# One block scale for the FP4 rounding, a map addition on GpSimd, and fewer rows split, in a fused attention and feed-forward kernel

**Profile.** How to read it: one execution, slowest core, us unless ns; L and a number is a source line. 1 busy time by engine, 2 the same in 40 slices (tenths; PEclk the granted TensorE clock), 3 DMA queues, 4 the chain that set the end, 5 groups by cost and what they waited for, 6 DMA issues and landing times.

```text
span 153.4 us, 2949 instructions; the slowest of 8 cores (149.3 to 153.4 us)
## 1 busy us (share of the span) xinstructions
PE 130.5 (85%) x934; PEld 74.9 (49%) x934; DVE 127.3 (83%) x264; ACT 99.1 (65%) x252; POOL 68.5 (45%) x87
## 2 busy tenths in 40 slices
PE   6859775999797898589976899889999998979991
PEld 6646554566554233133232234344565655547781
DVE  1362894899999999999999989998779999999911
ACT  1510655868588999987999989989852631453310
POOL 7993358802421365899880153232505433130300
PEclk9955697899999999959999999999999999999999
DMA  4760188599996752354002210200021000000111
GB/s 116 172 219 0 68 152 274 137 241 210 192 367 220 169 124 78 80 135 112 0 2 53 34 43 20 55 2 0 4 46 51 2 0 4 0 27 0 34 34 51
DMA packets 14677, 13.54 MB, mean 88 GB/s; under 512 B 2776, under 2 KB 13044, under 8 KB 14663
## 3 DMA queue, kind: packets, MB, share of 16 engines
q1 hardware_dynamic: 13713, 12.46, 32.4%
q10 hardware_dynamic: 950, 0.90, 2.2%
HBM read 9.72 MB, written 3.64 MB: 87 GB/s over the span
## 4 chain that ended last, share of the span: by engine, by line
PE 31%; DVE 26%; ACT 12%; issue 6%; DVEq 0%; ACTq 0%
PE ps L1144 11%; DVE neg_max L1286 11%; PE ps L1117 11%; ACT probs L852 9%; PE ps L1175 5%; PE ps L1103 3%; DVE steps_home L1229 2%; DVE scaled_home L1225 1%; DVE steps_home L1221 1%; DVE temp_home L1329 1%; ACT kv_parts L753 1%; PE ps L1157 1%; DVE temp_home L443 1%; DVE w_small L1205 1%; DVE h_small L1205 1%
## 5 line engine op out<-in xcount | busy, mean ns | idle before, releaser
L852 ACT ACTIVATE probs<-ps,neg_max 128x549 f32<-128x549 f32 x73 | 51.8, 719 | 8.7 <-DVE neg_max L1286 7.7
L1286 DVE TENSOR_REDUCE neg_max<-ps 128x1 f32<-128x549 f32 x73 | 49.7, 717 | 3.9 <-PE ps L1103 3.7
L1103 PE MATMUL ps<-v_stack,k_stack 128*128 128x275 bf16 (+3 forms) x132 | 23.2, 290 | 7.7 <-ACT probs L852 7.3
L1117 PE MATMUL ps<-probs,q_scaled 128*32 128x275 f32 (+6 forms) x340 | 25.6, 398 | 0.8 <-ACT kvq L753 0.4
L1144 PE MATMUL ps<-w_gate_up_t,x_home 128*128 128x352 f32 (+2 forms) x80 | 23.2, 467 | 1.4 <-ACT x_home L753 1.3
L1103 PEld LDWEIGHTS ps<-v_stack,k_stack 128*128 128x128 bf16 (+1 forms) x132 | 7.8, 100 | 24.6 <-ACT probs L852 21.0
L1144 PEld LDWEIGHTS ps<-w_gate_up_t,x_home 128*128 128x128 f32 (+2 forms) x80 | 12.2, 174 | 9.2 <-ACT x_home L753 2.3
L1117 PEld LDWEIGHTS ps<-probs,q_scaled 128*32 128x32 f32 (+1 forms) x340 | 8.9, 111 | 13.1 <-issue 9.5
L852 ACT ACTIVATION_READ_ACCUMULATOR probs<-ps,neg_max 128x1 f32 x73 | 14.9, 204 | 0.0
L987 PE MATMUL ps<-kvq_w_home,a_normed_t 128*128 128x256 f32 x48 | 14.6, 449 | 0.0
L1175 PE MATMUL ps<-w_down_t,kvq_w_home 128*128 128x256 f32 (+5 forms) x72 | 12.6, 348 | 0.3 <-DVE temp_home L1329 0.3
(11 more groups left out here) (119 smaller groups left out, 218.5 us busy)
## 6 DMA issues: line engine op xcount, KB each, us to landing
split_scratch<-kv_parts SPq DMA_DIRECT2D x4, 384.0 KB, 3.9
w_raw<-w_rows_dram SPq DMA_DIRECT2D x4, 352.0 KB, 7.1
v_stack<-split_scratch SPq DMA_DIRECT2D x18, 68.6 KB, 3.2
k_stack<-split_scratch SPq DMA_DIRECT2D x18, 68.6 KB, 2.7
h_rows<-txt_dram SPq DMA_DIRECT2D x7, 128.0 KB, 6.1
kvq_w_home<-wkvq_dram ACTq DMA_DIRECT2D x3, 256.0 KB, 7.5
tok_w_home<-tok_wt_dram SPq DMA_DIRECT2D x2, 384.0 KB, 5.7
w_raw<-down_rows_dram SPq DMA_DIRECT2D x2, 352.0 KB, 6.5
```

Source lines behind the costliest of these rows:

```text
L852: act.activation(pt[:, g % PROBS, :], unit_scores(g), ACT.Exp, bias=negmax[:, qi % 2, n:n + 1], accum_out=zsum[:, qi % 2, n:n + 1]).then_i ...
L1103: mm = pe.matmul(bank(2 * slot + f, rows, o, o + s1 - s0, base), weights, columns, start=True, stop=True)
L1117: mm = pe.matmul(bank(b, 32, 0, s1 - s0, 32 * e), qs[lo:lo + k, s, c, j, :], pt[lo:lo + k, slot_of(qi, u), s0:s1], start=(c == 0), stop=(c ...
L1286: dve.tensor_reduce(negmax[:, qi % 2, n:n + 1], unit_scores(g), AX_X, ALU.max, negate=True)\
```

**Old kernel.**

| | before |
|---|---|
| median of 3 runs | 154.8 us (154.64 to 154.93) |
| the profiled execution's own time | 155.53 us |
| its span (slowest core, core 0) | 153.4 us; the cores take 149.3 to 153.4 us |
| busy in the span | PE 85%, DVE 83%, ACT 65%, POOL 45% |
| chain of waits, by line | PE L1144 11%; DVE L1286 11%; PE L1117 11%; ACT L852 9% |

**Reference program.**

```python
h = tok(x)                                   # 37 tokens: cls row, 36 patches @ W + b, all + pos_embed
h = concat([h, txt], axis=1)                 # 37 + 512 = 549 rows of 256
h = h + attn(layernorm(h))                   # 16 heads of 16; scores 549 x 549 in each
h = h + ffn(layernorm(h))

def fp4_quant_dequant(x):                    # blocks of 16 along the last dimension
    scale = max(|xb|) / 6.0
    scale = maximum(scale, 1e-12)
    xn = xb / scale
    q = _GRID[searchsorted(_MID, |xn|)] * sign(xn) * scale

def ffn(x):
    gate, y = quant(x) @ quant(w_gate).T, quant(x) @ quant(w_up).T
    return quant(silu(gate) * y) @ quant(w_down).T
```

**Change tried.** Three parts. (1) A quantiser made two scales for each block: `amax/6` for scaling back, and the same times `SHRINK` (1 + 2^-21), whose reciprocal scales forward. Now one scale, with the factor in it, serves both; the factor is taken out later, by the scale operand of the Silu, by the floor of the hidden quantiser, and by a multiplication with `SHRINK**-4` in the last addition. (2) The 37x256 token rows were built by two additions from PSUM and a third that added the position map. Now GpSimd adds the two maps beforehand, and the two additions remain. (3) Of K/V tile 0, only rows 0 to 31 are split and stored as parts, and only rows 16 to 127 are stored unsplit. `score2` and the handler `load_v0` of the sync engine are defined, but no word of the schedule uses them.

```diff
-SIXTH, TINY = 1.0 / 6.0, 1e-12
+SIXTH, TINY = 1.0 / 6.0 * SHRINK, 1e-12 * SHRINK
 ...
-max.7 rest.3 tok_product>6 max.8 store_q.2 exp.7 w_quant.1 store_parts.2 ...
+max.7 rest.3 tok_product>6 max.8 store_q.2 exp.7 add_maps w_quant.1 store_parts.2 ...
 ...
+    FIRST, LATER = 16, 32
 ...
+        def wait_tokens(eng):
+            b, n = bank_of("tok_product")
+            eng.wait_ge(emptied[b], n + 1)
+        def split_rows(k):
+            return LATER if k == 0 else projected[k].rows
         def split_rest(eng, k):
-            m, s = projected[k].rows, k % 2
+            m, s = split_rows(k), k % 2
 ... (the same in split_low, split_high, split_middle, store_parts)
             def store_kv():
-                sp.dma_start(kv_s[:, t.first:t.first + t.rows, :]...,
-                             kvq[0:t.rows, 0, 0:2 * D]...)
+                sp.dma_start(kv_s[:, t.first + a:t.first + t.rows, :]...,
+                             kvq[a:t.rows, 0, 0:2 * D]...)        # a = FIRST
 ...
+            def add_maps():
+                pool.wait_ge(maps_at, 48)
+                pool.tensor_tensor(pmap, pmap, bmap, ALU.add).then_inc(maps_added, 1)
 ...
-                act.activation(h_silu[...], bank(b, m, 0, HALF_FF), ACT.Silu)
+                act.activation(h_silu[...], bank(b, m, 0, HALF_FF), ACT.Silu, scale=SHRINK**-2)
 ...
             def block_scale(q):
                 dve.wait_ge(q.done, Q_MAX)
-                dve.tensor_scalar(q.inverse, q.amax, SIXTH * SHRINK, TINY * SHRINK, ALU.mult, ALU.max)\
-                    .then_inc(q.done, 1)
-                dve.tensor_scalar(q.scale, q.amax, SIXTH, TINY, ALU.mult, ALU.max).then_inc(q.done, 1)
+                dve.tensor_scalar(q.scale, q.amax, SIXTH, q.least, ALU.mult, ALU.max).then_inc(q.done, 1)
             def block_inverse(q):
-                dve.reciprocal(q.inverse, q.inverse).then_inc(q.done, 1)
+                dve.reciprocal(q.inverse, q.scale).then_inc(q.done, 1)
 ...
             def add_tokens():
-                dve.wait_ge(maps_at, 48)
-                dve.tensor_tensor(rows[:, 0:P], bank(b, N_TOK, 0, P), bmap[:, 0:P], ALU.add)
-                dve.tensor_tensor(rows[:, P:D], bank(b, N_TOK, 0, P, P // 2), bmap[:, P:D], ALU.add)\
+                dve.wait_ge(maps_added, 1)
+                dve.tensor_tensor(rows[:, 0:P], bank(b, N_TOK, 0, P), pmap[:, 0:P], ALU.add)
+                dve.tensor_tensor(rows[:, P:D], bank(b, N_TOK, 0, P, P // 2), pmap[:, P:D], ALU.add)\
                     .then_inc(emptied[b], 1)
-                dve.wait_ge(emptied[b], n + 1)
-                dve.tensor_tensor(rows, rows, pmap, ALU.add).then_inc(tok_add, 1)
 ...
             def final(k):                     # both forms, the half-width one too
-                dve.tensor_tensor(c_out[0:m, k % 2, :], bank(b, m, 0, D), hall[0:m, k, :], ALU.add)
+                dve.scalar_tensor_tensor(c_out[0:m, k % 2, :], bank(b, m, 0, D), SHRINK**-4, hall[0:m, k, :],
+                                         ALU.mult, ALU.add)
```

More of the change, by code:

```diff
@@ L39 @@
 FEED = [(448, 101), (320, 128), (192, 128), (64, 128), (0, 64)]
-PIECES_OF = {128: [(0, 128)], 101: [(0, 96), (96, 101)], 64: [(0, 64)], 37: [(0, 32), (32, 37)]}
+PIECES_OF = {128: [(0, 128)], 32: [(0, 32)], 101: [(0, 96), (96, 101)], 64: [(0, 64)], 37: [(0, 32), (32, 37)]}
 TERMS_K = [0, 0, 0, 1, 1, 2]
@@ L50 @@
 LN_STATS, LN_MEAN, LN_EPS, LN_RSTD, LN_NORMED = range(1, 6)
-Q_MAX, Q_FLOOR, Q_SCALE, Q_INVERSE, Q_SCALED, Q_STEPS, Q_SUMMED, Q_ROUNDED, Q_DONE = range(1, 10)
+Q_MAX, Q_SCALE, Q_INVERSE, Q_SCALED, Q_STEPS, Q_SUMMED, Q_ROUNDED, Q_DONE = range(1, 9)
 Tile = namedtuple("Tile", "i rows first")
 Norm = namedtuple("Norm", "rows stats mean_var var_eps rstd out done")
-Quantiser = namedtuple("Quantiser", "values scaled steps amax inverse scale done floored")
+Quantiser = namedtuple("Quantiser", "values scaled steps amax inverse scale done floored least")
 SCHEDULE = """
@@ L72 @@
 w_add_d.1 middle.2 load_k.1 turn_q.0>7 high.3 low_d.2 score.7 move_q.0 w_take_d.1 score.8 take_q.2 score.9
-max.7 rest.3 tok_product>6 max.8 store_q.2 exp.7 w_quant.1 store_parts.2 max.9 exp.8 load_raw.3 score.10 add_tokens
+max.7 rest.3 tok_product>6 max.8 store_q.2 exp.7 add_maps w_quant.1 store_parts.2 max.9 exp.8 load_raw.3 score.10 add_tokens
 load_raw.4 exp.9 score.11 load_feed.3 a_stats.4 middle.3 turn_q.1>6 load_raw.5 invert.0.0 max.10 scale_q.0.0
@@ L165, in fusion_program @@
     QUARTERS = [(a, min(a + QUARTER, T)) for a in range(0, T, QUARTER)]
+    FIRST, LATER = 16, 32
+    assert first_row[0] * T >= (PROJECTED[0][0] + FIRST) * D and first_row[0] * T <= (PROJECTED[0][0] + LATER) * D
     def pairs(qi):
@@ L220, in fusion_program @@
             continue
-        if name == "score":
+        if name in ("score", "score2"):
             scored[args[0] % SLOTS] += 1
@@ L345, in fusion_program @@
         warmed = sem("warmed")
-        tok_add = sem("tok_add")
+        maps_added = sem("maps_added")
         a_done = sems("a_done", TILES)
@@ L397, in w_of @@
                              w_small[:, r, 0, :], w_small[:, r, 1, :], w_small[:, r, 2, :], w_done[r],
-                             floored("w", r))
+                             floored("w", r), TINY)
         def x_of(k):
@@ L403, in x_of @@
                              c_small[0:m, s, 0, :], c_small[0:m, s, 1, :], c_small[0:m, s, 2, :], x_done[k],
-                             floored("x", k))
+                             floored("x", k), TINY)
         def h_shape(k):
@@ L415, in h_of @@
                              h_small[0:m, s, 0, 0:b], h_small[0:m, s, 1, 0:b], h_small[0:m, s, 2, 0:b], h_done[k],
-                             floored("h", k))
+                             floored("h", k), TINY * SHRINK**2)
         def feed_parts(k):
@@ L507, in load_stack @@
             for k in needs[qi]:
-                queue.wait_ge(parts_stored[k], transfers(projected[k].rows))
+                queue.wait_ge(parts_stored[k], transfers(split_rows(k)))
             if qi >= 3:
@@ L557, in store_kv @@
             def store_kv():
-                t = projected[0]
+                t, a = projected[0], FIRST
                 for name in ("proj_k", "proj_v"):
@@ L561, in store_kv @@
                     sp.wait_ge(emptied[b], n + 1)
-                sp.dma_start(kv_s[:, t.first:t.first + t.rows, :].rearrange("x r c -> r x c"),
-                             kvq[0:t.rows, 0, 0:2 * D].rearrange("p (x c) -> p x c", x=2)).then_inc(kv0_stored, 16)
+                sp.dma_start(kv_s[:, t.first + a:t.first + t.rows, :].rearrange("x r c -> r x c"),
+                             kvq[a:t.rows, 0, 0:2 * D].rearrange("p (x c) -> p x c", x=2)).then_inc(kv0_stored, 16)
             def store_parts(k):
@@ L567, in store_parts @@
                 sp.wait_ge(kv_done[k], KV_LOW)
-                for a, b in PIECES_OF[t.rows]:
+                for a, b in PIECES_OF[split_rows(k)]:
                     sp.dma_start(split_s[:, t.first + a:t.first + b, :].rearrange("x r c -> r x c"),
@@ L637, in _ @@
                  "load_raw": load_raw, "load_patches": load_patches, "load_tok": load_tok, "load_maps": load_maps,
-                 "store_parts": store_parts, "store_kv": store_kv, "load_k0": lambda: load_first(sp, 0, kst0, k0_in),
+                 "store_parts": store_parts, "store_kv": store_kv, "load_k0": lambda: load_first(sp, 0, kst0, k0_in), "load_v0": lambda: load_first(sp, 1, vst0, v0_in),
                  "store_q": store_q, "load_k": lambda qi: load_stack(sp, 0, kst, TERMS_K, qi),
@@ L731, in take_steps @@
                 pool.tensor_tensor(q.steps, q.scaled, q.steps, ALU.subtract).then_inc(q.done, 1)
-            run({"clear_first": clear_first, "clear_stacks": clear_stacks, "clear_q": clear_q, "rest": lambda k: split_rest(pool, k),
+            run({"add_maps": add_maps, "clear_first": clear_first, "clear_stacks": clear_stacks, "clear_q": clear_q, "rest": lambda k: split_rest(pool, k),
                  "low": lambda k: split_low(pool, k),
@@ L799, in split_high @@
                 if k >= 2:
-                    act.wait_ge(parts_stored[k - 2], transfers(projected[k - 2].rows))
+                    act.wait_ge(parts_stored[k - 2], transfers(split_rows(k - 2)))
                 copy(parts[0:m, s, 0, :], kvq[0:m, s, 0:2 * D]).then_inc(kv_done[k], 1)
             def split_middle(k):
-                m, s = projected[k].rows, k % 2
+                m, s = split_rows(k), k % 2
                 act.wait_ge(kv_done[k], KV_REST)
@@ L883, in silu @@
                 if k < 2:
-                    act.wait_ge(tok_add, 1)
+                    wait_tokens(act)
                 else:
@@ L887, in silu @@
                     act.wait_ge(emptied[ub], un + 1)
-                act.activation(h_silu[0:m, k % 2, f * HALF_FF:(f + 1) * HALF_FF], bank(b, m, 0, HALF_FF), ACT.Silu)\
+                act.activation(h_silu[0:m, k % 2, f * HALF_FF:(f + 1) * HALF_FF], bank(b, m, 0, HALF_FF), ACT.Silu,
+                               scale=SHRINK**-2)\
```

(20 more changed lines are left out.)

**Estimate beforehand.** VectorE was taken to bound 34.6 to 102.0 us, sharing the feed-forward with TensorE. A gross gain of 1.3 us, less 0.3 and 0.1 us, left 0.9 us of 154.8 us: 153.9 us, range 152.9 to 154.9 us.

**Effect.** The edit saved 0.88% of the run time.

The changed kernel takes 153.57 us, the median of 22 runs (the kernel before in the same comparison: 154.64 us). The ratio is 0.9912, with a 95% interval of 0.9889 to 0.9935, so it is 0.88% faster, about 1.36 us (0.0088 x 154.64), with 1.0 to 1.7 us inside the interval. The profiled execution took 152.98 us; its slowest core has a span of 151.2 us. Runs in which one die was held at a lower clock are left out of every ratio and mean here.

The account below looks back on a forecast made before the run.

Parts of the forecast that it names:

- The smaller stores bring nothing: Stores of K and V: no gain expected, as the first scores waited last for a ScalarE copy, not a transfer.
- One removed scale frees 0.10 us of VectorE: In the quantisers: a scale shows 0.19 us, but the next starts 0.10 us after it, so removal gains 0.10 us.
- the failed step: From 34.6 to 102.0 us: VectorE sets the pace, so time removed there (0.6 and 0.42 us) returns almost one for one.
- The feed-forward yields 0.3 us: In the feed-forward: perhaps three of nine removed scales lie on the chain of waits, worth 0.3 us.
- 0.1 us for waits: Charge of 0.1 us for units that would wait for exponentials or matmuls instead of VectorE.
- the sum: Whole kernel: gross gain 1.3 us, less charges of 0.3 and 0.1 us, leaving 0.9 us.
- GpSimd's addition takes back 0.3 us: Behind GpSimd's 1.16 us subtraction: the map addition, about 0.6 us, may hold VectorE back; charged at 0.3 us.
- The strongest rival: Map addition delays VectorE 0.6 us; shifted ring order costs about a microsecond beyond gains: 155.3 us; chance of slower 0.15.
- The forecast of 0.6 us: Length of the map addition on GpSimd, about 0.6 us, by half the columns of its 1.16 us subtraction.

**Why the prediction was right in its sum, and where a step of it failed.**

The prediction said 153.9 us, 0.9 us faster, in a range of 152.9 to 154.9 us; measured are 153.57 us, and 1.36 us faster by the ratio (1.0 to 1.7 us).

**The main cause** of the gain is VectorE time that is no longer spent: 16 small operations and one addition. It was shown both ways. With the single scale alone the kernel was about 0.8 us faster (ratio 0.995, interval 0.9918 to 0.9983), with the map addition alone likewise (ratio 0.9948, interval 0.9914 to 0.9981), and with a second small operation put back into each quantiser of the changed kernel the ratio went from 0.9912 to 0.9973. The intervals are wide; the spans of cores are sharper. Over all cores with a mean granted clock of 0.944 the mean span was 152.38 us before (56 cores), 151.75 us with the single scale alone (19), 151.89 us with the map addition alone (18), 152.36 us with the fewer rows alone (19), 151.37 us after (11), and 151.95 us after with the small operations put back (23): 0.6 us for the scales and 0.5 us for the addition, 1.0 us for all. Cores whose TensorE was at half speed (1.2 GHz) in the same three places (near 21 to 27, 61 to 68 and 95 to 99 us) are called like cores below. In them, the stretch from the last score maximum to the first of the two last additions goes 45.39, 45.06, 45.05 and back to 45.39 us (before, scale alone, after, operation put back).

**The smaller stores bring nothing: right.** Alone they gave a ratio of 1.0012, with every stretch of the like core unchanged within 0.1 us, though 0.33 MB less were written.

**One removed scale frees 0.10 us of VectorE, not the 0.19 us of its row: right.** With two scales the reciprocal starts 0.31 us behind the first, with one 0.22 us behind it. How little of that reaches the time is the subject of the failed step below. Even where such an operation showed 0.84 us, at 122.16 us of the page's core before, its removal saved under 0.1 us: the first small operation there still shows 0.83 us in the kernel after, since what holds it now holds the one that remains. The rows show what that is: the long operation ends 0.03 us behind a GpSimd multiplication that was already running when it started (119.61 + 1.38 = 120.99 us, and 120.19 + 0.83 = 121.02 us).

```profile
119.61 1.38 POOL L449 TENSOR_TENSOR scaled_home<-temp_home,h_small 128x704 f32<-128x704 f32 x1 [1.02 <-DVE h_small L1240]
...
120.19 0.83 DVE L1236 TENSOR_SCALAR c_small<-c_small 128x16 f32<-128x16 f32 x1
121.06 0.25 DVE L1240 RECIPROCAL c_small<-c_small 128x16 f32<-128x16 f32 x1
```

The Trainium skill, page "VectorE: DVE Perf Modes", section "The TRN2 errata", says that an operation of VectorE on SBUF pays a fixed cost, measured at about 150 cycles, and that VectorE runs at 0.96 GHz; my estimate from these figures is 0.16 us, however few elements it has. The durations of 0.17 to 0.19 us agree roughly; the price of one in a row of them was 0.10 us here, by the starts.

**The feed-forward yields 0.3 us: right**, 0.34 us were measured. Eight scales were removed there, not nine; at 0.10 us each they would have given 0.8 us. The windows of that stretch, core 6 of before and core 0 of after, show where the rest went: VectorE's busy time fell from 36.95 to 36.12 us, but its idle time rose from 8.44 to 8.93 us, 0.32 us of that in waits for TensorE.

```profile
104.04:149.43 45.39, 43.03 (x279) 27.94 (x271) 36.95 (x83) 20.42 (x52) 12.80 (x15) 1.00 0.07 18
```
```profile
103.05:148.10 45.05, 42.94 (x279) 27.95 (x271) 36.12 (x75) 20.49 (x52) 12.83 (x15) 1.00 0.07 19
```

The columns are: stretch, its length, busy time of PE, PEld (TensorE's weight loads), DVE, ACT and POOL with the number of instructions, granted clock, share of DMA, GB/s.

**The step that failed is the first one: VectorE sets the pace from 34.6 to 102.0 us, so what leaves it there shortens the time almost one for one** (0.42 us for the third token addition and 0.6 us for six scales, 1.0 us in all, less 0.1 us for waits). In like cores the stretch from the token addition to the last score maximum shortened by only 0.40 to 0.44 us; with the addition alone it gave 0.31 to 0.35 of its 0.42 us, with the six scales alone 0.15 to 0.19 of their 0.6 us. The windows of that stretch, core 6 of before and core 0 of after, show it:

```profile
38.43:104.04 65.61, 57.91 (x499) 24.32 (x496) 61.66 (x132) 59.49 (x160) 31.61 (x39) 0.92 0.43 92
```
```profile
37.84:103.05 65.21, 57.62 (x499) 24.40 (x496) 60.68 (x124) 59.53 (x160) 31.71 (x40) 0.92 0.38 90
```

VectorE's busy time fell by 0.98 us (61.66 to 60.68 us), just as the sum had it. But its idle time rose by 0.58 us (3.95 to 4.53 us), where the sum had 0.1 us for waits. In cores with only the first two places at half speed the idle time rose less, by 0.3 to 0.45 us, and the stretch shortened by 0.5 to 0.7 us. Two things show why.

First, the windows were read from core 0, and it was no typical core. Between the same two marks its VectorE was idle for 1.5 of 63.8 us; in the seven other cores of that execution it was idle for 2.5 to 4.7 us.

Second, the time gained was partly given back at waits for TensorE. Against core 6 of before, and measured from VectorE's first subtraction in the split of K and V, the eleventh score maximum of the kernel after (core 0) comes 0.65 us sooner, but the eighteenth only 0.32 us. Between them VectorE has a wait that core 6 of before did not have, for the projection of the token tile on TensorE:

```profile
45.65 0.41 DVE L1240 RECIPROCAL w_small<-w_small 128x44 f32<-128x44 f32 x1
46.38 0.42 DVE L1278 TENSOR_TENSOR kvq<-ps,temp_home 37x256 f32<-37x256 f32 x1 [0.32 <-PE ps L1030]
```

Before, VectorE came to that same place without an idle moment (core 6):

```profile
46.78 0.41 DVE L1216 RECIPROCAL w_small<-w_small 128x44 f32<-128x44 f32 x1
47.11 0.40 DVE L1254 TENSOR_TENSOR kvq<-ps,temp_home 37x256 f32<-37x256 f32 x1
```

The bracket reads: idle for 0.32 us, ended by TensorE's product of line 1030. It is not new in every core: cores 3, 4, 5 and 7 of before already waited 0.31 to 0.53 us there, and all eight cores of after wait 0.11 to 0.53 us. From the twenty-sixth maximum to the fifty-second the lead over core 6 of before stays at 0.51 to 0.53 us, although scales were removed there too. With the single scale alone the lead grows by 0.10 us at the fifteenth maximum and has lost it at the eighteenth, and grows by 0.08 us at the fifty-third and has lost it at the fifty-sixth: a removed scale buys its 0.10 us, and a few units later it is often gone.

**GpSimd's addition takes back 0.3 us, by holding VectorE: wrong in its mechanism.** The rounding step of VectorE beside it took 1.85 us in the kernel after and 1.86 us before. In all 48 profiled cores of the six kernels it took 1.84 to 1.86 us, whether GpSimd had a map addition beside it, had one later, or had none. It was the addition that became longer, 1.37 us in core 0 of after:

```profile
35.23 1.37 POOL L704 TENSOR_TENSOR out_rows<-out_rows 37x256 f32<-37x256 f32 x1
```

With the map addition alone, the lead grew by 0.45 us right behind the token rows, the full price of the removed operation. The loss came later, by the wait above. So two errors of the sum partly cancelled: new waits priced at 0.1 us that cost 0.58 us in like cores, and a charge of 0.3 us for a delay that never came. The sum had 0.6 us for this stretch, and 0.40 to 0.44 us were measured in like cores; that it came so near is luck in part. The strongest rival, a delay of VectorE by the full 0.6 us and a shifted order, fell with the same rows. It was priced at 155.3 us, but a microsecond more than all that is gained would have ended at 155.8 us.

**What the sum left out** are 0.1 us in the first stretch, where two scales were removed, and the clock. The cores explain 0.9 to 1.0 of the 1.36 us, by like cores and by the mean spans above. The interval of the ratio begins at 1.0 us, so the rest may be no more than noise. It may also lie in how many cores had a mean granted clock of 0.944: 56 of 200 before, 11 of 112 after, and 23 of 25 runs before had at least one, 9 of 14 after. As the metric is the slowest core, fewer of them count. A third place at half speed is what most of these cores have, and its cost is seen between cores 6 and 3 of before: from the fifty-second maximum to the last they took 23.0 and 21.8 us. In all cores of the six kernels this takes 22.9 to 23.2 us with half speed near 95 to 99 us, and 21.7 to 21.8 us without. The windows of core 6, and then of core 3:

```profile
92.00:96.00 4.00, 3.25 (x25) 1.71 (x26) 3.97 (x10) 4.00 (x13) 1.02 (x2) 0.98 0.18 39
96.00:99.00 3.00, 3.00 (x9) 1.48 (x8) 1.65 (x4) 1.70 (x7) 0.00 (x0) 0.50 0.16 44
```
```profile
92.00:96.00 4.00, 3.20 (x27) 1.57 (x25) 3.97 (x10) 4.00 (x14) 1.31 (x3) 1.00 0.17 39
96.00:99.00 3.00, 2.93 (x15) 1.65 (x14) 2.91 (x7) 2.59 (x8) 0.29 (x1) 1.00 0.17 47
```

Ahead of 96 us TensorE was busy 3.25 of 4.00 us in one and 3.20 in the other, so these rows do not tell why only core 6 fell. At half speed it was busy all 3.00 us and did 9 matmuls in place of 15, and VectorE was busy only 1.65 us. Whether the change itself made the third low stretch rarer stays open. The share of such cores was 19 of 48 with fewer rows alone, 19 of 72 with the scale alone, 18 of 88 with the map addition alone and 23 of 80 with the small operation put back, so none of the three parts alone, and not the changed kernel with the operations put back, came as low as 11 of 112.

**What to carry to other kernels.**

Read how busy an engine is from several cores before calling a stretch bound by it; the slowest core of one execution can be the odd one, as core 0 was here. Price a small operation in a row of small ones by the distance between starts (0.10 us), not by its duration (0.19 us, once 0.84 us). And where three engines pass units round a ring, do not expect all of what leaves the busiest one: of 1.0 us, 0.4 us came out in like cores and 0.5 to 0.7 us in cores with one place less at half speed. Compare busy and idle time of one stretch, before and after, in cores with the same clock pattern: what the busy time loses and the idle time gains is not won.

**What the runs showed of the hardware.**

GpSimd's addition of two 37x256 maps took 0.71 or 0.72 us in the 13 cores where VectorE ran only score maxima beside it, which read PSUM. It took 1.36 or 1.37 us in the seven where VectorE was for 0.78 us of it in a rounding step with two inputs in SBUF, and 0.90 to 1.21 us in the four where they overlapped for 0.3 to 0.6 us. Both kinds stand side by side in one execution of the kernel after: 1.37 us in core 0, 0.72 us in core 1. The forecast of 0.6 us, by half the columns of another row, is near the first only. The Trainium skill, page "GPSIMD Engine Reference", section "Specifications", says that GpSimd shares its SBUF interfaces with VectorE and contends with VectorE instructions that have two SBUF inputs; the durations agree with it.

A small scale of VectorE that takes long waits for GpSimd. In all 48 profiled cores, each of the 143 small scales that took over 0.5 us started while a GpSimd operation was running, and ended 0.02 to 0.05 us behind it. The scales that started beside none took 0.11 to 0.19 us.

The last stretch, from the last score maximum to the last addition, repeats to 0.04 us: it took 45.37 to 45.41 us in all 32 profiled cores of the four kernels that have two small operations in each quantiser, and 45.05 to 45.08 us in 15 of the 16 cores of the two that have one (44.72 us in the other).
